# A fused mixer and two-layer transformer: late mixer groups spread over the steps, and the end of the last layer reordered with its token shift done by matmuls

**Profile.** One profiled execution on the slowest core, in us unless ns is written; L12 is line 12 of the kernel. 1 busy time (PEld: TensorE's weight loads), 2 busy tenths in 40 slices (PEclk: granted clock), 3 DMA queues, 4 the chain that ended last, 5 costly groups with the idle time before them and its releaser, 6 DMA issues.

```text
span 408.1 us, 10763 instructions
## 1 busy us (share of the span) xinstructions
PE 350.4 (86%) x3856; PEld 292.7 (72%) x3856; DVE 330.6 (81%) x760; ACT 283.7 (70%) x869; POOL 290.7 (71%) x225
## 2 busy tenths in 40 slices
PE   1637659959989999999999999999999999987781
PEld 0526548748778788888887888888888888866561
DVE  4887987897999688968896889688969897945653
ACT  2744649847779788878887887888787868755320
POOL 5662986886997878788875888587858886870222
PEclk9886968988999999999999999999999999998967
DMA  7901104202423052205320532053104310220110
GB/s 224 281 10 52 28 0 137 50 18 60 122 60 91 4 146 63 68 1 146 70 59 3 149 75 51 2 150 85 42 2 124 87 38 1 60 62 0 27 51 26
DMA packets 40682, 27.84 MB, mean 68 GB/s; under 512 B 20483, under 2 KB 34870, under 8 KB 40630
## 3 DMA queue, kind: packets, MB, share of 16 engines
q1 hardware_dynamic: 40630, 27.16, 25.7%
HBM read 13.51 MB, written 2.89 MB: 40 GB/s over the span
## 4 chain that ended last, share of the span: by engine, by line
PE 55%; DVE 24%; ACT 8%; issue 7%; POOL 2%; DMA 2%; POOLq 0%; SPq 0%; DVEq 0%; ACTq 0%
PE bank L727 7%; PE upper L710 6%; PE upper L682 5%; PE upper L688 5%; PE bank L769 5%; PE bank L567 4%; PE bank L571 3%; PE bank L568 3%; ACT probs L937 3%; PE bank L649 3%; PE upper L658 3%; PE upper L649 3%; DVE ss L1203 2%; DVE rot_sin L1190 2%; PE upper L703 2%
## 5 line engine op out<-in xcount | busy, mean ns | idle before, releaser
L937 ACT ACTIVATE probs<-upper,neg_max 128x128 f32<-128x128 f32 x256 | 90.4, 369 | 46.0 <-DVE neg_max L1245 45.9
L491 POOL TENSOR_TENSOR rn<-floored,minus_half 128x16 f32<-128x16 f32 x32 | 94.3, 2948 | 24.6 <-DVE floored L1206 24.6
L526 POOL TENSOR_TENSOR rot<-rot_cos,rot_sin 128x512 f32<-128x512 f32 x64 | 82.0, 1304 | 40.7 <-DVE rot_sin L1190 30.9
L535 POOL TENSOR_TENSOR rot<-rot,rn 128x1024 f32<-128x1024 f32 x32 | 61.4, 1917 | 2.5
L567 PE MATMUL bank<-wqkv_hi,act_t_hi 128*128 128x512 f32 x96 | 43.9, 457 | 11.4 <-DVE o_tok L1257 4.5
L937 ACT ACTIVATION_READ_ACCUMULATOR probs<-upper,neg_max 128x1 f32 x256 | 53.0, 207 | 0.0
L1245 DVE TENSOR_REDUCE neg_max<-upper 128x4 f32<-128x512 f32 x64 | 43.1, 683 | 10.7 <-PE upper L710 10.6
L1190 DVE TENSOR_TENSOR rot_cos<-bank,tab 128x512 f32<-128x512 f32 x64 | 43.5, 680 | 2.6 <-DVE y L1283 1.3
L682 PE MATMUL upper<-const,probs 128*128 128x128 f32 x256 | 36.3, 284 | 8.9 <-ACT probs L937 8.8
L1190 DVE TENSOR_TENSOR rot_sin<-bank,tab 128x512 f32<-128x512 f32 x64 | 43.4, 678 | 0.0
L1203 DVE TENSOR_REDUCE ss<-sq 128x16 f32<-128x1024 f32 x32 | 38.6, 1207 | 2.6 <-ACT sq L988 2.6
(11 more groups left out here) (164 smaller groups left out, 841.3 us busy)
## 6 DMA issues: line engine op xcount, KB each, us to landing
v_mid<-v_tok SPq DMA_DIRECT2D x64, 128.0 KB, 2.3
tab_raw<-tables SPq DMA_DIRECT2D x8, 512.0 KB, 3.6
h_tok<-group_in SPq DMA_DIRECT2D x14, 128.0 KB, 3.0
x_res<-group_in SPq DMA_DIRECT2D x28, 64.0 KB, 1.8
wqkv_raw<-wqkv SPq DMA_DIRECT2D x2, 768.0 KB, 8.7
x_in<-x SPq DMA_DIRECT2D x4, 256.0 KB, 4.2
head_scale<-head_scales SPq DMA_DIRECT2D x8, 128.0 KB, 4.2
group_in<-y SPq DMA_DIRECT2D x4, 256.0 KB
```

The lines of the kernel that those rows point to most:

```text
L491: pool.tensor_tensor(rn[:, 0:2 * HEADS], floored[:, 0:2 * HEADS], minus_half[:, :], ALU.pow).then_inc(rn_ready, 1)
L526: pool.tensor_tensor(halves(rot[cur.par]), halves(rot_cos), halves(rot_sin)[:, :, ::-1, :], ALU.add).then_inc(rot_added, 1)
L535: pool.tensor_tensor(rot[cur.par][:, :, :], rot[cur.par][:, :, :], rn[:, 0:2 * HEADS].unsqueeze(2).broadcast_to([P, 2 * HEADS, DH]), ALU.m ...
L937: last = act.activation(probs[:, h, :], s_bank[half][:, (h % 4) * P:(h % 4 + 1) * P], ACT.Exp, bias=neg_max[a.par][:, h:h + 1], accum_out= ...
```

**Starting point.**

| | before |
|---|---|
| median of 3 runs | 408.24 us (407.77 to 408.62) |
| the profiled execution: its own time, its span | 409.95 us, 408.1 us |
| TensorE matmul (PE) busy | 350.4 us, 86% |
| VectorE (DVE) busy | 330.6 us, 81% |
| GpSimd (POOL) busy | 290.7 us, 71% |
| ScalarE (ACT) busy | 283.7 us, 70% |
| share of the chain that ended last | PE 55%, DVE 24%, ACT 8%, waiting for nothing visible 7%, POOL 2%, DMA 2% |

**Reference program.**

```python
x = x + layernorm(mixer(layernorm(x)))        # mixer: 2 projections, sigmoids, a scan over tokens, W_out
z = layernorm(x)
for l in range(2):
    h = shift_token(z)                        # columns 64:128 come from the token before; token 0 gets zeros
    q, k, v = split(h @ wqkv[l], 3)           # 8 heads of 64
    q, k = rotary(l2norm(q) * qs[l]), rotary(l2norm(k) * ks[l])
    z = z + local_attention(q, k, v) @ wo[l]  # windows of 64, each sees itself and the window before
    h = layernorm(shift_token(z)) * lg[l] + lb[l]
    a, g = split(h @ w1[l] + b1[l], 2)        # 341 columns each
    z = z + (a * gelu(g)) @ w2[l] + b2[l]
out = x + layernorm(z)
```

**Modification.** There are two parts. In the early steps, the mixer's values and scan of group 3 go from step t = 1 to t = 5, and the other late items (variances, additions, low parts, with GpSimd's roots and ScalarE's rows) each to a step of its own; `mixer_out(3)` goes from step 2 to step 6; at t = 2 `sum_squares` goes ahead of `save_probs`. GpSimd's scaling of tables 1 to 3 goes behind `xf_ready`, and its two low parts stand around the roots of group 0.

The end is written anew. The second step of the last pass is written out inside `ending` and reordered. The last group's h2 is no longer built by DMA: VectorE writes its columns 0:64 with an added instruction a tile, and TensorE makes columns 64:128 by two matmuls with shift matrices, which ScalarE copies. Statistics, roots and normalisation of it go tile by tile. The up-projections of the last two groups use other banks of PSUM and go, the first of them, between the attention work of the last tiles. The table of the gelu is loaded by an added instruction of one element. The last addition of the input to the output is on VectorE in place of GpSimd.

```diff
...
+        h2_last = normed[:, 2 * GT:3 * GT, :]
+        shift_mat = normed[:, 3 * GT:3 * GT + 2, :]
...
-        MIX_OUT = [0, 1, 3, 3]
+        mix_bank = [bank[4], bank[5], bank[7], bank[3]]
...
-        LATE = {2: 1, 5: 2, 8: 3}
-        FIXED = {GT * g + 10: g for g in range(GROUPS)}
-        LEAD_ROOTS = {0: (1, 1), 1: (2, 1), 3: (1, 2), 4: (2, 2), 5: (1, 3), 7: (2, 3)}
+        LATE = {2: 1, 4: 2, 10: 3}
+        FIXED = {GT * g + 14: g for g in range(GROUPS)}
+        LEAD_ROOTS = {0: (1, 1), 1: (2, 1), 2: (1, 2), 3: (2, 2), 7: (1, 3), 8: (2, 3)}
...
-            for j in range(GT):
-                scale_table(0, j)
-            lead_roots(1, 0, 1, 1, 1)
-            lead_roots(2, 0, 1, 1, 1)
-            pool.wait_ge(w_high, 1)
-            for n in (1, 2):
+            def low_part(n):
+                pool.wait_ge(w_high, 1)
                 lo, raw, hi, cols = low_pieces(0)[n]
                 pool.tensor_tensor(lo[:, cols], raw[:, cols], hi[:, cols].bitcast(F32), ALU.subtract).then_inc(low_split, 1)
+            pool.wait_ge(scan_done, 1)
+            scale_table(0, 0)
+            low_part(2)
+            lead_roots(1, 0, 1, 1, 1)
+            low_part(1)
+            lead_roots(2, 0, 1, 1, 1)
+            pool.wait_ge(xf_ready, 1)
+            for j in range(1, GT):
+                scale_table(0, j)
...
+            def last_roots(k):
+                pool.wait_ge(last_var, k + 1)
+                pool.tensor_tensor(last_floor[:, k:k + 1], last_mv[:, k, 1:2], eps[:, 0:1], ALU.add).then_inc(last_floored, 1)
+                pool.wait_ge(last_floored, k + 1)
+                pool.tensor_tensor(last_rn[:, k:k + 1], last_floor[:, k:k + 1], minus_half[:, 0:1], ALU.pow).then_inc(last_root, 1)
...
             def ending():
-                deviation_roots(LAST, h2_var, h2_floored, h2_dev)
+                deviation_roots(LAST - 1, h2_var, h2_floored, h2_dev)
+                output_roots(GROUPS - 2)
+                last_roots(0)
+                last_roots(1)
                 add_input(GROUPS - 3)
-                for g in (GROUPS - 2, GROUPS - 1):
-                    output_roots(g + 1)
-                    add_input(g)
+                last_roots(2)
+                last_roots(3)
+                output_roots(GROUPS - 1)
+                add_input(GROUPS - 2)
+                output_roots(GROUPS)
...
+            def move_tokens(a):
+                if a.slot == 0:
+                    pe.wait_ge(shift_built, 1)
+                    pe.wait_ge(carry_in, 16 * (LAST - 1))
+                    pe.wait_ge(k_rot, 2 * DEPTH * TILES)
+                    pe.wait_ge(squared, 2 * DEPTH * TILES)
+                need(pe, move_saved, a.slot)
+                pe.wait_ge(xa_ready, a.t + 1)
+                out_ap = moved_bank[:, 64 * a.slot:64 * a.slot + 64]
+                pe.matmul(out_ap, shift_mat[:, 0, :], x_last[:, a.slot + 1, 64:128], start=True, stop=False)
+                pe.matmul(out_ap, shift_mat[:, 1, :], x_last[:, a.slot, 64:128], start=False, stop=True).then_inc(token_moved, 1)
+            def transpose_last():
+                for k in range(GT):
+                    pe.wait_ge(last_ready, k + 1)
+                    last = pe.transpose(h2t_bank[:, k * P:(k + 1) * P], h2_last[:, k, :], ident)
+                last.then_inc(h2t_done, 1)
...
+                    if cur.t == 6:
+                        mixer_out(3)
                     if ffn:
                         transpose_h2(G - 1)
                     if prev.valid:
                         scores(prev)
-                    if cur.t == 2:
-                        pe.wait_ge(mix_saved, 2)
-                        mixer_out(3)
                     if ffn:
-                        feed_forward(G - 1, (G - 1) // GROUPS, min(cur.t + 1, DEPTH * TILES + 4))
+                        feed_forward(G - 1, (G - 1) // GROUPS, cur.t + 1)
...
             def ending():
-                third, last = tile(DEPTH * TILES - 2), tile(DEPTH * TILES - 1)
-                project_out(tile(DEPTH * TILES - 3))
+                first, second, third, last = FINAL
+                F, layer = LAST - 2, DEPTH - 1
+                project_out(first)
+                transpose_probs(third, 0)
+                transpose_probs(third, 1)
+                transpose_qk(last)
+                transpose_o(second)
+                move_tokens(first)
+                pe.wait_ge(q_saved, last.t + 1)
+                pe.wait_ge(k_saved, last.t + 1)
+                scores(last)
+                transpose_h2(F)
+                mix_values(third)
+                project_out(second)
+                pe.wait_ge(h2t_saved, F + 1)
+                up_high(F, layer, 0, 0)
                 transpose_probs(last, 0)
                 transpose_probs(last, 1)
                 transpose_o(third)
+                move_tokens(second)
+                pe.wait_ge(h2_split, F + 1)
+                up_high(F, layer, 0, 1)
+                up_low(F, layer, 0)
                 mix_values(last)
-                transpose_h2(LAST - 2)
                 project_out(third)
                 transpose_o(last, pt_bank[0])
-                feed_forward(LAST - 2, DEPTH - 1, DEPTH * TILES + 3, lambda: project_out(last, pt_bank[1]))
+                move_tokens(third)
+                project_out(last)
+                up(F, layer, 1)
+                move_tokens(last)
+                pe.wait_ge(ot_saved, last.t + 1)
+                pe.wait_ge(o_ready, last.t + 1)
+                up(F, layer, 2)
+                down(F, layer, 0)
+                transpose_last()
+                down(F, layer, 1)
+                down(F, layer, 2)
+                F = LAST - 1
+                pe.wait_ge(h2t_saved, F + 1)
+                pe.wait_ge(move_saved, GT)
+                for c in range(3):
+                    up(F, layer, c)
                 pe.wait_ge(y_read, LAST)
-                transpose_h2(LAST - 1)
-                feed_forward(LAST - 1, DEPTH - 1, DEPTH * TILES + 4)
+                for c in range(3):
+                    down(F, layer, c)
...
+            def save_moved(k):
+                act.wait_ge(token_moved, k + 1)
+                act.copy(h2_last[:, k, 64:128], moved_bank[:, 64 * k:64 * k + 64]).then_inc(move_saved, 1)
+            def build_shifts():
+                act.copy(shift_mat[:, 0, 0:1], zeros[:, 0:1])
+                act.copy(shift_mat[:, 0, 1:P], ident[:, 0:P - 1])
+                act.copy(shift_mat[:, 1, 1:P], zeros[:, 1:P])
+                act.copy(shift_mat[:, 1, 0:1], ident[:, P - 1:P]).then_inc(shift_built, 1)
...
             def ending():
-                third, last = tile(DEPTH * TILES - 2), tile(DEPTH * TILES - 1)
+                first, second, third, last = FINAL
+                exponentials(third, 0)
+                exponentials(third, 1)
+                save_probs(third)
+                save_qk(last)
+                save_o(second)
+                save_moved(0)
+                save_h2(LAST - 2, DEPTH - 1)
                 exponentials(last, 0)
                 exponentials(last, 1)
                 save_probs(last)
+                save_moved(1)
                 save_o(third)
-                save_h2(LAST - 2, DEPTH - 1)
+                act.activation(warm[:, 1:2], zeros[:, 0:1], ACT.Gelu)
                 save_o(last, pt_bank[0])
-                gelus(LAST - 2, DEPTH - 1)
+                save_moved(2)
+                gelus(LAST - 2, DEPTH - 1, (0,))
+                save_moved(3)
+                gelus(LAST - 2, DEPTH - 1, (1, 2))
                 save_h2(LAST - 1, DEPTH - 1)
                 gelus(LAST - 1, DEPTH - 1)
...
                 if t == 1:
                     add_mixed(1)
+                if t == 2:
+                    mixed_variances(2)
+                if t == 3:
+                    add_mixed(2)
+                if t == 4:
+                    low_part(3)
+                if t == 5:
                     mixer_values(3)
                     mixer_scan(3)
-                if t == 2:
-                    mixed_variances(2)
-                if t == 4:
-                    add_mixed(2)
-                    mixed_variances(3)
-                if t == 5:
-                    low_part(3)
                 if t == 6:
                     low_part(4)
                 if t == 7:
+                    mixed_variances(3)
+                if t == 8:
                     add_mixed(3)
...
+                if a.group == LAST - 1:
+                    steps.mark(dve.tensor_tensor(h2_last[:, a.slot, 0:64], src[:, 0:64], x_res[:, a.slot, 0:64], ALU.add))
                 dve.tensor_tensor(dst, src[:, 0:DIM], x_res[:, a.slot, :], ALU.add).then_inc(xa_ready, 1)
...
+                    if cur.t == 2:
+                        sum_squares(cur)
                     if mid.valid:
                         save_probs(mid)
                     if ffn:
                         normalise_tiles(h2, h2, h2_dev, G).then_inc(h2_ready, 1)
+                    if cur.valid and cur.t != 2:
```

(110 more changed lines are left out.)

60 lines of the change are left out of this document (38 added, 22 removed).

**After the run.** Run time went down by 2.7%.

The changed kernel takes 397.54 us (median of 4 runs, 396.74 to 398.05), beside 408.17 us for the kernel before: a ratio of 0.9728, 95% interval 0.9699 to 0.9758; the two medians differ by 10.6 us. The profiled executions differ by 11.9 us in their spans (408.1 and 396.2 us); each traced execution was longer than the median of its kernel (409.95 and 398.05 us).

A forecast was written before the change was run, and what follows sets the result against it. The prediction saw a serial chain at the end with TensorE idle, and early waits behind VectorE's group 3 work; about 7.5 us from the end and 3 us from the early steps gave 397.5 us, range 391.5 to 402.5 us.

The forecast's parts named there:

- 7.5 us from the end: Last tile to the end of the kernel: the sum of the gains and the give-back there, about 7.5 us less.
- 3 us from the early steps: Early steps: about 3.5 us and some 1 us saved, 1.5 us given back, sum about 3 us less.
- the old DMA on the serial chain: Behind the last output projection: the shift by DMA is in a serial chain, TensorE idle nearly all of 11 us.
- The gap behind the last output projection: Chain from the last output projection to the last up-projection: 5 us less with matmul shift, early tiles and filled gap.
- The clock: End of the kernel: TensorE stays busy and keeps the higher clock, 2 us less.
- Filling the gap by pulling work ahead: End: the up-projection of the group before, pulled among the last tiles' attention work, fills the gap; part of the 5 us.
- the last tile's scores come 1.5 us earlier: Attention of the last tile: its scores come earlier, 1.5 us less.
- VectorE's order ahead of the last gates: End: sum, statistics and output of the group before stand ahead of the last gates on VectorE; about 1.5 us given back.
- The last addition: End of the kernel: the addition of 1.26 us on GpSimd goes to VectorE and saves some 0.6 us.
- 3.5 us in step 1: Early steps: the first maximum no longer stands behind group 3's scan and values on VectorE; about 3.5 us saved.
- 1.5 us given back: Steps t = 5 and 8, which take the items over with VectorE nearly full: 1.5 us given back.
- Operations that slow down beside GpSimd: Prologue: the normalisation that took 3.02 us beside GpSimd's low parts gets some 1 us shorter.

**Why the prediction was right on the whole, and where a step missed.**

The prediction gave 397.5 us, 7.5 us from the end and 3 us from the early steps; measured were 397.54 us, and with each part alone 7.4 us and 3.2 us.

**The main cause.** The larger part of the gain is the new end: with the early steps put back to the old ones the kernel took 400.68 us beside 408.11, 7.4 us less. It comes from two things that belong together: the last group's statistics and normalisations go tile by tile, and its token shift is short enough for that, two matmuls and a copy in place of a DMA. With the DMA put back in that order, each tile waiting for its transfer, the kernel took 404.34 us and not 397.54, which gives back 6.8 us and leaves what the early steps bring alone (404.95 us). There a tile's shift by DMA, 127 rows in one transfer, takes 3.4 us behind 0.5 us of issue, and three stood in a row; with the matmuls a tile's statistics start about 1.9 us after its residual (373.60 to 375.49).

A page of the Trainium skill, "DMA: Bandwidth & Descriptors", section "Anatomy of one DMA", puts about 2.0 us on the fixed part of a DMA issued from GpSimd, whatever its size. These were issued from SyncE with 32 KB and took 3.4 us here, so the price goes by the trace.

The 6.8 us are not what the DMA cost in the kernel before. The prediction put the old DMA on the serial chain and let TensorE idle for nearly all of the 11 us to the last up-projection. The chain of the trace before goes another way:

```profile
381.85 0.69 ACT gelu_g L967
...
382.56 0.75 DVE gated L1269
383.31 0.79 DVE stats L1211 x4
```

The last tile's residual was there at 378.4, and the statistics started when VectorE was through with the gates of the group before, without a wait for the DMA. TensorE was busy 7.4 of these 11.6 us, 6.65 of them with the feed-forward of that group, as the windows show (length first, then TensorE's busy us):

```profile
378.10:381.80 3.70, 3.70 (x16) 2.43 (x15) 2.00 (x7) 2.55 (x3) 0.00 (x0) 1.00 0.30 65
381.80:385.00 3.20, 2.95 (x25) 2.75 (x24) 2.73 (x12) 0.68 (x1) 0.34 (x2) 1.00 0.04 7
385.00:389.70 4.70, 0.74 (x5) 0.48 (x5) 3.86 (x14) 0.69 (x1) 2.50 (x4) 0.87 0.20 56
```

What the new end shortened is that queue: three of the four tiles have their statistics ahead of the last residual, those of the last tile start 1.9 us behind it, and what is left of that feed-forward runs beside them. The shift matmuls in the old order were not run; the trace shows no wait there that they would remove.

**The gap behind the last output projection.** I estimated 5 us less between it and the last up-projection. The trace shows 5.5 us less (11.59 to 6.06), and so does the one with the new end alone (6.06). The size held, though the DMA was not what filled the gap before.

**The clock.** I estimated 2 us since TensorE stays busy. The last up-projection ran its 18 matmuls in 7.0 us before, at a granted clock of 0.50 in the first 5.5 us, behind 3.2 us of idle TensorE; after, it took 4.4 us, from 379.48 to 383.9, at 1.00, right behind other matmuls. The matmuls are 0.43 us at the lower level and 0.23 us at full speed. This gain of 2.6 us held, but 1.3 of it was not collected: the down-projection waited for the gates.

**Filling the gap by pulling work ahead.** I named this as part of the gain. With the first chunk of the group before put behind the last tile the kernel took 398.59 us, 1.05 us more, and 1.3 us more in the traces. It is a small term.

**The step that missed: the last tile's scores come 1.5 us earlier.** They did not in the trace after: from the rotation of t = 31 to the last tile's first maximum it takes 15.02 us against 14.10 before. Granted clocks of 0.69 and 0.66 stretched the transposes ahead of it (0.85 us for four, against 0.44). Where the clock stayed at 1.00, in the kernel with the new end alone and in the one with the last gates moved, it takes 13.40 us, 0.7 us earlier than before. So the mechanism is worth 0.7 us at the best: the values of the tile before went behind the scores and gave 1.08 us, but a pair of shift matmuls and the residual's added write came in.

**VectorE's order ahead of the last gates.** I let VectorE give back 1.5 us there. With the three gates moved ahead of the output normalisation of the group before, the kernel took 394.25 us, 3.3 us less in the medians; but the stretch that the edit changes, from the last up-projection to the end, got 1.4 us shorter (16.72 to 15.36), and the rest of the difference lies where the two programs are the same. So the size held. VectorE is in order, and this normalisation waits 1.48 us for GpSimd's roots and takes 1.12 us; all three gates and the down-projection stood behind it. Of these 2.6 us 1.4 reach the end: the down-projection started at 385.18 and could have started at about 383.8, when the last up-projection was through. The sum and the statistics ahead of it cost nothing, as they end at 381.8 and the first gelu at 381.9.

**The last addition.** 1.26 us on GpSimd became 0.69 us on VectorE; from the last sum to the end of the span 0.6 us less. This held.

**The early steps: the sum held, its terms did not.** Forecast were 3.5 us in step 1, 1 us in the prologue, and 1.5 us given back. In the traces step 1 gave 4.2 us (12.95 to 8.79) and the prologue 2.0 us. I had not priced step 4, which held two mixer items: it fell from 12.26 to 8.10 us, and step 5 from 11.98 to 10.03. At t = 8 the kernel was 11.4 us ahead. Then 6 us were given back, where I had allowed 1.5: step 8 got the addition of group 3 beside the statistics of the first feed-forward and rose from 8.10 to 12.25 us, VectorE busy in 12.08 of them. TensorE was idle 4.3 us in it, and the granted clock was 0.92 in the step that followed, which took 1.3 us longer than before. That this is the cause is shown by one edit: with the addition put into step 9, where VectorE waits for the down-projection, the two steps took 4.8 us less at full clock, and the kernel 391.77 us. So the errors of the early part, gains unseen and a loss too small, cancelled: that the sum came to 3 us is luck.

**Operations that slow down beside GpSimd.** I counted 1 us for the normalisation freed of GpSimd's low parts. It fell from 3.02 us to 1.11. By the Trainium skill, "GPSIMD Engine Reference", section "Specifications", GpSimd shares its interfaces to SBUF, the memory that holds the tensors on the chip, with VectorE and the two contend where VectorE's instruction runs in a 2-port mode or has two inputs in SBUF. The traces agree where GpSimd multiplies: beside its scaling of `rot` the scan took 2.75 us and the table product 1.83 us, while a product with an input in PSUM, where TensorE's results lie, took the same 0.68 us as ever. Beside GpSimd's roots they took 1.28 and 0.39 us, so it matters what GpSimd does.

**What to carry to other kernels.**

A wait placed in an in-order engine's program costs by how much it delays the work that sets the end, not by how long it lasts: a wait and a normalisation of 2.6 us held three gates and a down-projection and cost 1.4 us. Move such work behind everything that another engine needs. When items are spread over steps, count what each step already holds. An item belongs into a step where that engine waits for another; put beside a second one, in a step in which the engine is full, it costs its own length, can push what follows beside slower company (2.8 and 1.4 us here), and was followed by a lower clock on TensorE. A shift by one partition for which an in-order engine stops tile by tile is better two small matmuls with shift matrices than a DMA, 6.8 us here; where other work fills the time of the transfer, as at the end of the kernel before, the trace shows no wait for the DMA. And before a difference of medians is put down to one edit, see whether the traces differ in the stretch that the edit changes.

**What the runs showed that I had not expected.**

The granted clock is not fixed by the program. The four executions of the kernel after had mean granted clocks of 0.960 to 0.977. The kernel with the last gates moved has the same instructions up to the last up-projection and the same 2.0 us of idle TensorE ahead of the last scores: there the stretch of these scores ran at 1.00, in the kernel after at 0.66 to 0.69, which makes 1.6 us up to the last up-projection. GpSimd's power operation took longer with more columns: 0.55 us for one column of 128 partitions, mostly 1.01 us for 4 and 2.95 us for 16, so four roots taken one by one take 2.2 us of GpSimd where one operation takes 1.01; here they were off the chain.
